# Weights on the scattered rows, and gathers that add, in a Mamba and mixture-of-experts kernel

**Trace summary.** One profiled execution on the slowest core, in us unless ns is written; L12 is line 12 of the kernel. 1 busy time (PEld: TensorE's weight loads), 2 busy tenths in 40 slices (PEclk: granted clock), 3 DMA queues, 4 the chain that ended last, 5 costly groups with the idle time before them and its releaser, 6 DMA issues.

```text
span 3175.4 us, 35516 instructions
## 1 busy us (share of the span) xinstructions
PE 2478.4 (78%) x10000; PEld 1482.7 (47%) x10000; DVE 2488.7 (78%) x3450; ACT 1384.3 (44%) x2258; POOL 1709.0 (54%) x1290
## 2 busy tenths in 40 slices
PE   5567676697869888697978879697987979687783
PEld 3344444454545455454544545454554545454441
DVE  1888888888888887888888888888978888887202
ACT  2453535354544445354444544354453545432221
POOL 1554656465655656565564756556564656555212
PEclk9778777898979989898998989898998989898987
DMA  2762432223223333333332333333333343333455
GB/s 68 260 241 89 136 103 78 80 93 100 84 80 110 121 99 114 113 107 113 103 120 90 127 106 113 105 101 117 111 112 103 115 128 99 94 113 124 158 185 186
DMA packets 187309, 373.15 MB, mean 118 GB/s; under 512 B 23024, under 2 KB 23024, under 8 KB 187120
## 3 DMA queue, kind: packets, MB, share of 16 engines
q1 hardware_dynamic: 146576, 263.91, 26.2%
q0 software_dynamic: 20480, 67.13, 6.3%
q10 hardware_dynamic: 20064, 39.85, 3.4%
HBM read 212.99 MB, written 157.81 MB: 117 GB/s over the span
## 4 chain that ended last, share of the span: by engine, by line
PE 42%; DVE 27%; issue 14%; POOL 8%; ACT 6%; DMA 3%; DVEq 0%; SPq 0%; POOLq 0%; ACTq 0%
PE work L1011 32%; DVE h L805 10%; DVE acc L819 7%; PE hT L1016 6%; POOL u L557 5%; DVE xc L843 2%; PE work L1016 2%; PE work L1064 2%; ACT decay L690 1%; DMA y_row<-result_scratch,rows_of 1%; DVE acc L816 1%; DVE xc L866 1%; ACT L690 1%; ACT sz L729 1%; DVE shift L884 1%
## 5 line engine op out<-in xcount | busy, mean ns | idle before, releaser
L557 POOL TENSOR_TENSOR u<-xc,b_ring 128x1024 f32<-128x1024 f32 x512 | 1205.0, 2357 | 1057.9 <-DVE h L805 787.0
L690 ACT ACTIVATE decay<-dt,neg_a 128x512 f32<-128x512 f32 x1024 | 705.8, 691 | 1048.9 <-DVE h L805 1035.4
L1016 PE MATMUL hT<-ident,h 128*128 128x128 f32 x4096 | 690.4, 308 | 441.7 <-DVE acc L819 298.3
L819 DVE SCALAR_TENSOR_TENSOR acc<-hT,ct,acc 128x512 f32<-128x512 f32 x960 | 700.2, 730 | 226.8 <-PE hT L1016 200.7
L1016 PEld LDWEIGHTS hT<-ident,h 128*128 128x128 f32 x4096 | 531.3, 158 | 687.7 <-DVE acc L819 388.4
L1011 PE MATMUL work<-w_exp,xeT 128*128 x1536 | 724.4, 616 | 26.7 <-issue 19.1
L805 DVE TENSOR_TENSOR_SCAN h<-decay,h_last,u 128x512 f32<-128x512 f32 x512 | 652.1, 1274 | 44.2 <-ACT decay L690 20.0
L805 DVE TENSOR_TENSOR_SCAN h<-decay,u 128x512 f32<-128x512 f32 x512 | 620.5, 1212 | 57.3 <-ACT decay L690 51.1
L1011 PE MATMUL work<-xnT,w_in 128*128 128x512 f32 x1024 | 476.9, 610 | 0.8 <-ACT xnT L705 0.8
L1011 PEld LDWEIGHTS work<-w_exp,xeT 128*128 128x128 f32 x1536 | 286.1, 196 | 347.1 <-issue 346.7
L1011 PEld LDWEIGHTS work<-xnT,w_in 128*128 128x128 f32 x1024 | 190.5, 196 | 201.3 <-issue 196.2
(11 more groups left out here) (143 smaller groups left out, 1914.6 us busy)
## 6 DMA issues: line engine op xcount, KB each, us to landing
b_ring<-b_scratch SPq DMA_DIRECT2D x256, 256.0 KB
xe<-row_scratch SPq DMA_DIRECT2D x180, 256.0 KB
result_scratch<-ye SPq DMA_DIRECT2D x180, 256.0 KB
row_scratch<-x_out ACTq DMA_DIRECT2D x32, 1024.0 KB, 4.8
xn<-in_x SPq DMA_DIRECT2D x64, 256.0 KB, 4.5
x<-in_x SPq DMA_DIRECT2D x64, 256.0 KB, 5.3
x_scratch<-x SPq DMA_DIRECT2D x64, 256.0 KB, 2.9
x_out<-x_scratch SPq DMA_DIRECT2D x56, 256.0 KB, 3.9
```

The source lines that it names most:

```text
L557: nc.gpsimd.tensor_tensor(out=u[:, at:at + 2, :], in0=xc[:, half, 2 * k:2 * k + 2, :], in1=b_ring[:, n % ROWS:n % ROWS + 1, :].to_broadcas ...
L690: nc.scalar.activation(decay_bank[g % 2][:], dt[:, half, :], ACT.Exp, scale=neg_a[:, c, n:n + 1]).then_inc(decay_ready, 1)
L819: nc.vector.scalar_tensor_tensor(out=acc[:, q, :], in0=hT_bank[q % 2][:], scalar=ct[:, ip, q, m:m + 1], in1=acc[:, q, :], op0=ALU.mult, op ...
L1016: last = nc.tensor.transpose(ps[:, k * P:(k + 1) * P], tile(k), ident[:])
```

**Timings so far.**

| | before |
|---|---|
| median of 3 runs, us | 3176.71 (3176.48 to 3183.27) |
| profiled execution, us | 3177.25 |
| its span, us | 3175.4 |
| VectorE busy, us | 2488.7 (78%) |
| TensorE busy, us | 2478.4 (78%) |
| GpSimd busy, us | 1709.0 (54%) |
| ScalarE busy, us | 1384.3 (44%) |
| mean granted TensorE clock | 0.877 |

**Task.**

```python
x = x + ssm(layernorm(x))          # in_proj, conv of 4 taps, silu
#   h = exp(dt * A) * h + dt * B * x_conv ; y = sum_n(h * C)   16 states
#   out_proj((y + D * x_conv) * silu(z))
...
top_p, top_i = jax.lax.top_k(softmax(layernorm(x) @ router_w + router_b), 2)
w = top_p / (sum(top_p) + EPS)
y_all = einsum('nh,ehd->ned', layernorm(x), expert_weights)
out = einsum('nk,nkh->nh', w, take_along_axis(y_all, top_i)) / sum(w)
x = x + out                        # up to factors of 1 + 1e-10
```

**Patch.** Every result row is linear in the row that was sent to the expert, so the gate weight can be put on either.

- A new step `weigh` on ScalarE multiplies the normalised row by the first weight into `x_first` (one buffer) and by the second in place; the two scatters send these, each tile's first one from `x_first`. A weighing waits for the first scatter of the tile before.
- The gather DMAs add their rows to the fetched tile in `x_out` (two buffers now), the second gather of a tile waiting for the first. VectorE's `add_row` goes, and with it `y_row`, whose room for tables becomes `table_row`.
- The norm shifts (minus mean times rstd) are made on GpSimd, in two operations, in place of one on VectorE.
- Three tables `rows_of` are used in turn; the copies of `slots_age` go.
- All positions in the four tables are new, and the h transposes are listed by a running count, with the first two of a state ahead of the side steps of the place before.

```diff
     COMBINE = {
-        "fetch": [5.11683, 22.7847, 34.5, 55.6916],
-        "gather": [15.6426, 17.949, 30.0917, 33.8501, 43.5463, 44.9267, 60.6907, 66.4345],
-        "add_row": [14.5656, 15.6964, 30.5375, 32.961, 43.8803, 51.4044, 61.5012, 66.9],
-        "store": [18.4553, 32.5, 50.9667, 64.5],
+        "fetch": [6.43, 26.69, 31.82, 46.2],
+        "gather": [17.4, 21.01, 29.67, 35.48, 50.48, 55, 59.51, 66.9],
+        "store": [20.79, 36.24, 56.3, 66.9],
...
-        "norm2_shift": [14.7745, 19.1645],
...
+        "weigh": [41.45, 46.24, 51.02, 56.3],
+        "scatter": [44.25, 49.55, 52.3, 56.87],
...
-        rows = [fetch[0]] + [[fetch[q + 1][:1], [("add_row", q, 0), ("add_row", q, 1), ("store", q)], fetch[q + 1][1:]] for q in range(Q)]
+        rows = [fetch[0]] + [[fetch[q + 1], [("store", q)]] for q in range(Q)]
...
+    def transposed_at(at):
+        def last(at):
+            return min(at - C - LAG + HT, (at + 1) // C * C - 1)
+        return range(last(at - 1) + 1, last(at) + 1)
...
-        for n in range(N):
-            m, blk = (N - 1, -1) if n == 0 else (n - 1, 0)
-            summing = tail if n == 0 else scan
-            if summing:
-                steps += [("h_T", m, 0, blk), ("h_T", m, 1, blk)]
-            if scan and n + 1 < N:
-                steps.append(("load_b", n + 1, 0))
-            elif do_prep and n + 1 == N:
-                steps.append(("load_b", 0, 1))
-            for c in range(C):
-                if scan:
-                    steps += [("u", n, c // 2)] * (c % 2 == 0) + [("decay", n, c), ("scan", n, c)]
-                if summing:
-                    steps.append(("h_sum", m, c, blk))
-                    if c + 2 < Q:
-                        steps.append(("h_T", m, c + 2, blk))
-                if scan and j % 2 == 0 and c == 1 and n > 0:
-                    steps.append(("keep_h", n - 1))
-                steps += place[n * C + c]
+        for at in range(N * C):
+            n, c = at // C, at % C
+            if c == 0:
+                if scan and n + 1 < N:
+                    steps.append(("load_b", n + 1, 0))
+                elif do_prep and n + 1 == N:
+                    steps.append(("load_b", 0, 1))
+            if scan:
+                steps += [("u", n, c // 2)] * (c % 2 == 0) + [("decay", n, c), ("scan", n, c)]
+            k = at - C - LAG
+            if scan if k >= 0 else tail:
+                steps.append(("h_sum", k % (N * Q) // Q, k % Q, k // (N * Q)))
+            for t in transposed_at(at):
+                if scan if t >= 0 else tail:
+                    steps.append(("h_T", t % (N * Q) // Q, t % Q, t // (N * Q)))
+            if scan and j % 2 == 0 and c == 1 and n > 0:
+                steps.append(("keep_h", n - 1))
+            steps += place[at]
...
-        rows_of = [sb(f"rows_of{i}", [P, SQ, TOP], u32) for i in range(2)]
-        weight_of = [sb(f"weight_of{i}", [P, SQ, TOP]) for i in range(3)]
+        rows_of = [sb(f"rows_of{i}", [P, SQ, TOP], u32) for i in range(3)]
+        weight_of = sb("weight_of", [P, Q, TOP])
...
-        x_out = sb("x_out", [P, D])
-        y_row = sb("y_row", [P, D])
-
-        token_shift = y_row[:, 0:SQ * TOP * E].rearrange("p (t k e) -> p t k e", t=SQ, k=TOP)
-        past = y_row[0:1, SQ * TOP * E:SQ * TOP * E + XT * E].rearrange("p (i e) -> p i e", i=XT)
+        x_out = sb("x_out", [P, 2, D])
+        x_first = sb("x_first", [P, D])
...
                     elif s[0] == "fetch":
                         q = s[1]
                         first = (j - 5) * T + q * P
-                        if closing(j):
-                            sync.wait_ge(stored[q % 2], 16 * (2 * (j - 5) + q // 2))
-                        if not closing(j) or q == 0:
-                            wait(sync, stored[(q + 1) % 2], 16 * (2 * (j - 5) + (q + 1) // 2))
-                        elif j == BLOCKS + 1 and q == 1:
-                            sync.wait_ge(scattered[0], 16 * TOP * BLOCKS)
+                        wait(sync, stored[q % 2], 16 * (2 * (j - 5) + q // 2))
                         sync.wait_ge(x1_stored[q], 16 * (j - 4))
-                        sync.dma_start(x_out_of(j, q), x1_dram[first:first + P, :]).then_inc(x_out_loaded[q % 2], 16)
+                        sync.dma_start(x_out[:, q % 2, :], x1_dram[first:first + P, :]).then_inc(x_out_loaded[q % 2], 16)
                     elif s[0] == "store":
                         q = s[1]
                         first = (j - 5) * T + q * P
-                        sync.wait_ge(row_added, TOP * ((j - 5) * Q + q + 1))
-                        sync.dma_start(out[first:first + P, :], x_out_of(j, q)).then_inc(stored[q % 2], 16)
+                        sync.wait_ge(gathered[q % 2], 16 * TOP * (2 * (j - 5) + q // 2 + 1))
+                        sync.dma_start(out[first:first + P, :], x_out[:, q % 2, :]).then_inc(stored[q % 2], 16)
 
...
+                        nc.gpsimd.tensor_scalar(mean[:, two], mv[:, two, 0], -1.0, None, ALU.mult).then_inc(mean_ready, 1)
+                        pool.wait_ge(rstd_ready, p * 2 + k + 1)
+                        pool.wait_ge(mean_ready, p * 2 + k + 1)
+                        nc.gpsimd.tensor_tensor(out=shift1[:, two], in0=mean[:, two], in1=rstd[:, two], op=ALU.mult).then_inc(shift_ready, 1)
...
@@ -634,29 +641,26 @@
                                 pool.wait_ge(rows_loaded[k], 16 * HALF_XT // 2 * (j - 3))
                         if j == 1 and q == 0:
                             pool.wait_ge(rows_zeroed, 16 * ROW_ZEROS)
-                        for k in range(TOP):
-                            nc.gpsimd.indirect_dma_start(row_dram[:, :], bass.IndirectOffsetOnAxis(ap=row_at[:, at, k:k + 1], axis=0),
-                                                         x1[:, q, :], None).then_inc(scattered[q], 16)
+                        pool.wait_ge(weighed, (r * Q + q + 1) * TOP)
+                        nc.gpsimd.indirect_dma_start(row_dram[:, :], bass.IndirectOffsetOnAxis(ap=row_at[:, at, 0:1], axis=0),
+                                                     x_first[:], None).then_inc(first_scattered, 16)
+                        nc.gpsimd.indirect_dma_start(row_dram[:, :], bass.IndirectOffsetOnAxis(ap=row_at[:, at, 1:2], axis=0),
+                                                     x1[:, q, :], None).then_inc(scattered[q], 16)
                     elif s[0] == "gather":
                         q, k = s[1], s[2]
                         at = q + (1 - half) * Q
                         if q == 0 and k == 0:
                             for i in range(2):
                                 pool.wait_ge(rows_stored[i], 16 * XT // 2 * (pair - 2 + half))
-                            if half == 1:
-                                pool.wait_ge(aged, pair * AGE_STEPS)
-                                if j <= BLOCKS + 1:
-                                    pool.wait_ge(table_step, pair * TABLE_STEPS)
-                        if not closing(j):
-                            wait(pool, row_added, TOP * ((j - 5) * Q + q) + k)
-                        elif q == 0:
-                            pool.wait_ge(row_added, TOP * (j - 5) * Q)
-                            if j == BLOCKS + 1 and k == 1:
-                                pool.wait_ge(scattered[2], 16 * TOP * BLOCKS)
+                            pool.wait_ge(table_step, (pair - 1 + half - 1) * TABLE_STEPS)
+                        done = 2 * (j - 5) + q // 2
+                        if k == 0:
+                            pool.wait_ge(x_out_loaded[q % 2], 16 * (done + 1))
                         else:
-                            pool.wait_ge(row_added, TOP * ((j - 5) * Q + q - 1) + k + 1)
-                        nc.gpsimd.indirect_dma_start(y_row_of(j, k), None, res_dram[:, :],
-                                                     bass.IndirectOffsetOnAxis(ap=rows_of[1][:, at, k:k + 1], axis=0)).then_inc(gathered[k], 16)
+                            pool.wait_ge(gathered[q % 2], 16 * (TOP * done + 1))
+                        nc.gpsimd.indirect_dma_start(x_out[:, q % 2, :], None, res_dram[:, :],
+                                                     bass.IndirectOffsetOnAxis(ap=rows_of[(pair - 3 + half) % 3][:, at, k:k + 1], axis=0),
+                                                     compute_op=ALU.add).then_inc(gathered[q % 2], 16)
...
+                    elif s[0] == "weigh":
+                        q = s[1]
+                        if q == 0:
+                            act.wait_ge(weights_ready, r + 1)
+                        wait(act, first_scattered, 16 * (r * Q + q))
+                        wait_product(act, j, ("norm2_T", q))
+                        nc.scalar.activation(x_first[:], x1[:, q, :], ACT.Copy, scale=weight_of[:, q, 0:1]).then_inc(weighed, 1)
+                        nc.scalar.activation(x1[:, q, :], x1[:, q, :], ACT.Copy, scale=weight_of[:, q, 1:2]).then_inc(weighed, 1)
...
-                    elif s[0] == "norm_shift":
-                        k = s[1]
```

(96 more changed lines are left out.)

63 lines of the change are left out of this document (25 added, 38 removed).

**Outcome.** The edit saved 4.5% of the run time.

| | before | after |
|---|---|---|
| median, us | 3176.6 (3175.91 to 3183.27, 4 runs) | 3036.12 (3031.35 to 3041.8, 4 runs) |
| ratio to before, 95% interval | | 0.9554 (0.9532 to 0.9576) |
| span of the profiled execution, us | 3175.4 | 3031.7 |
| VectorE busy, us | 2488.7 | 2314.1 |
| first scan to end of last scan, us | 2829.0 | 2631.6 |

The kernel is 140.5 us faster. The last two rows of the table split the span at the scans: the scan part is 197.4 us shorter, the end is 52.0 us longer.

What follows compares the result with a forecast made beforehand. The prediction took VectorE and TensorE, both nearly full in the scan blocks, as the bound. From 3177 us it took 90 for VectorE's relief and added 20 given back at the end: 3107 us, range 3045 to 3165.

Steps and rivals of the forecast that it cites:

- Two engines are nearly full and hand the path to each other: Where scan blocks run, VectorE busy 345 and TensorE 334 of 400 us; VectorE's longest wait, 165.5 us, is for h transposes.
- Half of 180 us of VectorE's relief reaches the end, 90 us less: Scan blocks: additions, gather waits and shifts off VectorE, about 180 us; half counts, 12 blocks times 7 us plus some shifts.
- 96 additions and 12 blocks: Scan part: 96 of 104 row additions leave VectorE, about 105 us; 12 blocks gain 7 us each.
- 20 us given back at the end: Last tiles: chained gathers on one buffer cost 8 to 15 us more, last scatters waiting for x_first some 7 us.
- 8 to 15 were forecast: Last eight tiles, 45 us before: a buffer's turn becomes about 13 us for two tiles, 8 to 15 us more.
- The 7 us forecast for scatters that share the one buffer of weighted rows: At the end, x_first with one copy makes the last scatters wait for each other, some 7 us.
- ScalarE waits for the single buffer of weighted rows, which holds up the decays, 3210 us: In-order ScalarE: 64 weighings wait 2 to 3 us for x_first, delaying decays; time near 3210 us; chance of slower 0.12.
- 77 us were forecast: On ScalarE, busy 188 of 400 us: 128 added passes of about 0.6 us, 77 us.
- The other half of this rival: On GpSimd, adding gathers, slower than plain ones, hold its u; with the decays, near 3210 us; chance of slower 0.12.

**Why the prediction was wrong in size and in its reason.**

**The main cause is the order of the steps, not the relief of VectorE by the additions.** The forecast was 3107 us, between 3045 and 3165 us; the measured time is 3036.1 us, below the range. With the kernel before changed in three things only (the first two h transposes of a state listed ahead of the side steps of the place before, the new positions of the side steps, the norm shifts on GpSimd) and all additions left on VectorE, the time was 3034.7 us. The medians, by order ("late" transposes stand behind those side steps, as in the kernel before):

| order of steps | shifts on GpSimd, combine of before | all of the changed work |
|---|---|---|
| old positions, late transposes | 3138.2 | 3171.6 |
| old positions, early transposes | not run | 3197.0 |
| new positions, late transposes | 3262.4 | 3275.4 |
| new positions, early transposes | 3034.7 | 3036.1 |

The shifts gave 40 us in the old order (3178.6 to 3138.2 on one chip). The order gave 104 us by the medians (3138.2 to 3034.7), 98 us by their ratios to the kernel before (0.9868 and 0.9561). The weights on ScalarE with the adding gathers, with their own positions, gave nothing that can be told from zero (3034.7 and 3036.1): 45.6 us less in the scan part, 52.2 us more at the end. The new order with the shifts still on VectorE was run with late transposes only (3341.9 us), so the order's worth without moved shifts is open.

**Neither half of the order works alone.** In the kernel with all of the changed work the early transposes cost 25 us with the old positions, the new positions cost 104 us with late transposes, and both together save 136 us. The trace shows why for the transposes: TensorE does its matmuls in listed order. When a product of 16 large matmuls stood between the end of a state's scans and its transposes, VectorE, which needs them to go on, idled 6.36 us in one place. With the new positions and late transposes VectorE waited 267.5 us for transposes between 900 and 2500 us, with the early ones 79.9 us. That this order of matmuls is the engine's is also what the Trainium skill says, "TensorE: Matmul & The Clock Gate", section "Step-by-step: what each phase is for": only weight loads are pulled ahead, matmuls stay in program order; the trace agrees, with the transposes at 1369.79 us behind a product begun at 1363.82 us.

The old positions do worse with early transposes because the delay moves to ScalarE's side. All of the changed work in both, between 900 and 2500 us, late transposes first and early ones second: TensorE waited 26.1 and 112.3 us for a scan in front of the transposes, with side steps listed behind them; ScalarE waited 91.4 and 139.0 us for expert products and 9.1 and 65.0 us for transposed expert rows; VectorE waited 53.0 and 151.9 us for the decays, which ScalarE makes in its own listed order. In one place an expert product held up such rows, ScalarE stood 5.77 us for them and VectorE 6.45 us for the decay behind them. The chain is read from the traces; no run changed one link of it.

**Two engines are nearly full and hand the path to each other: this held.** It should have been read further: where the longest wait is for transposes, what stands ahead of them on TensorE sets the time. The prediction did not cost the new order at all; that is the step that failed. Its sign is in the first five iterations, which have no combine: they became 8.1 us shorter each, and moving the shifts alone gave 2.2 us of that.

**Half of 180 us of VectorE's relief reaches the end, 90 us less: too high for the relief itself.** In the old order, with all of the relief, VectorE was 137 us less busy in the scan part and that part was 51 us shorter (2829.0 to 2778.1 us); 39 us of that came with the shifts alone. VectorE's wait for the transposes had grown from 114.1 to 185.5 us. In the new order the removal of the additions was worth 45.6 us in the scan part (2677.1 to 2631.6 us). The sum also counted 96 additions and 12 blocks there; 87 additions, in 11 blocks, ran before the last scan ended. The total fell outside the range because the order brought what no term of the sum held: in the old order all of the changed work took 3171.6 us, only 4 us less than the kernel before beside it (3175.6 us).

**20 us given back at the end: the direction was right, the size was off, 52.0 us.** With plain gathers and additions on VectorE the end was 259.8 to 267.6 us long, with adding gathers 307.2 to 315.0 us, in every order tried. After the last expert result is sent off, 81.5 us pass (2950.2 to 3031.7), where 48.2 us did (3127.2 to 3175.4): 33 us, where 8 to 15 were forecast, because an adding gather lands after 4.7 to 5.1 us and not after 3.3 to 4.3, and two of them, a store and a fetch follow each other on each of two buffers. The other 19 us lie in the 213.4 us from the last scan to that point, now 232.1 us. SyncE, which also fetches the expert rows, waited 29.8 us for adding gathers there, where it had waited 9.2 us for VectorE's additions; whether that is the cause was not tested. The 7 us forecast for scatters that share the one buffer of weighted rows can't be seen: with the weighings and plain gathers the end was 267.6 us, and the six kernels without weighings lie between 259.8 and 266.5 us.

**ScalarE waits for the single buffer of weighted rows, which holds up the decays, 3210 us: it did not.** The 128 weighings took 91.2 us of ScalarE, where 77 us were forecast, and waited 7.8 us in all. VectorE did wait longer for decays, but it does so without any weighing too. Between 900 and 2500 us it waited 27.0 us for them before, 70.0 us in the kernel with the new order and the old combine, 64.2 us with the weighings and plain gathers, and 96.1 us in the kernel after. So the weighings add nothing to it, and the last rise comes with the adding gathers and their positions. The other half of this rival, adding gathers that hold up GpSimd's `u`, shows but is small: VectorE waited 22.2 us for `u` in the kernel after, 9.9 us with plain gathers.

**TensorE's clock moved with the order, and no run separates it.** Worked out from the mean granted clock and its two levels (1.2 and 2.4 GHz), TensorE stood at the lower one for 767 us with the shifts alone moved (0.878 of 3142.8 us) and for 671 us with the new order in addition (0.889 of 3024.0 us). Its busy time in the scan part, for the same matmuls, fell by 25 us (2250.6 to 2225.7 us), while that part became 113 us shorter (2789.9 to 2677.1 us). So the clock can be a part of the order's gain and not most of it. It may be all of the 17 us lost with early transposes alone in the kernel before: there the mean granted clock was 0.869 against 0.877, and TensorE was busy 16.4 us longer in a scan part that was 13.9 us longer.

**What to carry to other kernels.**

- Where engines run fixed lists of steps, read ahead of what the longest wait is for: the work listed before it on the engine that is waited for counts as much as the work of the engine that waits. A result that the critical engine needs next should stand ahead of filler work whose result is needed later, and the filler work has to be placed anew with it.
- A relief of one engine is worth little when another is nearly as full in the old order (137 us less busy, 51 us shorter here). Change of work and of order should be measured in all combinations; each half of the order here cost time alone.
- In a chain of DMAs at the end, where no other work hides them, an addition on an idle engine was cheaper than one in the gather: 261.4 and 267.6 us against 313.6 us. More buffers for the adding gathers were not tried.

**What the runs showed of the hardware.**

- An indirect gather of 128 rows of 2 KB that adds to its target held GpSimd for 1.54 us at the end and landed 4.7 to 5.1 us after its start; a plain one 0.94 us and 3.3 to 4.3 us. The software queue moved the same 67.13 MB in 28672 packets instead of 20480, with 10.5% instead of 6.3% of the DMA engines' time.
- An expert product took 3.69 us at a granted TensorE clock of 1.00 and 6.13 us at 0.60 in the mean. The two longest waits looked at (6.36 and 6.45 us) both stood behind products at a lowered clock (0.60 and 0.57).
- An addition on VectorE with both inputs in SBUF took 733 to 2835 ns (mean 1097) in the kernel before, beside GpSimd's products of 2.4 us each; the sums with one input in PSUM took 714 to 752 ns between 900 and 2500 us. The Trainium skill, "SBUF — State Buffer", section "SBUF: two separate sides", says that a VectorE operation with two SBUF inputs and a GpSimd operation that reads SBUF exclude each other for a whole instruction; the spread agrees with it, and no run here separated it.
- The 128x2 shifts stood at 743 and 958 ns in the mean on VectorE, in the kernel before. The same product on GpSimd took 195 ns, after one more operation of 230 ns.
